# Class tokens of a ViT block: value and output projections divided into two column groups

## The chip, the cores and the metric

The kernel runs on one core of one Trainium2 chip. The metric is the device time of one execution in microseconds (us), as the median of several executions. Everything is fp32. TensorE (PE) multiplies, and each `pe.matmul` of this kernel shows up in the trace as two weight loads and two matmul passes, so that a count of "x4" stands for two matmuls in the source. VectorE (DVE) and ScalarE (ACT) move results out of PSUM, GpSimd (POOL) takes roots and builds part of a decision tree, and SyncE (SP) issues most DMAs.

## The reference, cut to what matters

64 images are cut into 16 patches each, and a class token is put in front (17 tokens an image, 192 features). One transformer block follows: attention with 12 heads of 16, then a "fast feed-forward" over a tree of 21 nodes.

```python
h = patches(x) @ W + b + pos_emb                      # (64, 16, 192)
h = concatenate([broadcast(cls_tok), h], axis=1)      # (64, 17, 192)
n = layernorm(h)
q, k, v = split(n @ w_qkv.T + b_qkv)
h = h + softmax(q * 16**-0.5 @ k.T + 1.0) @ v @ w_out.T + b_out
n = layernorm(h)
logits = n @ weights_in.T                             # (64, 17, 21)
# from the root: node -> 2*node + 1 + (logit > 0), ten times;
# gelu of each visited logit is the weight of a row of weights_out
h = h + coeff @ weights_out
```

## The kernel before, in words

Patch tokens are worked in four stages s = 0 to 3 of 16 images (256 tokens, two tiles of 128). The 64 class tokens, all equal before attention, form one more tile of 64 rows (`TILES` = 8, the ninth tile). Each engine runs a list of calls written out by hand, in strict order, tied together by semaphores. There is no planner: what stands earlier in an engine's list runs earlier.

TensorE's list begins with warm-up matmuls, the patch projections (`project_first`, `project_second`, `project_patches`, L741 to L766) and transposes. Then come `cls_values` (L800 to L806), `values(0)` (L817), `keys(0)`, `queries(0)` (L834, L843), and so on for the other stages; scores (L854), transposed probabilities (`turn_probs`, L870), `attend` (L882, L895), transposed outputs (`turn_outputs`, L900, L910) and the output projections (`project_out`, `project_last`, L915).

**Value projection of the class tokens.** `cls_values` multiplies the normalised class tokens (96 features at a time, c = 0 and 1, 64 tokens) by `wvx`, which holds 192 value columns and, behind them, 21 columns for the tree's logits: E = 213 columns, into partitions 0 to 63 of PSUM bank 1. On DVE `copy_vcls` (L559 to L564) reads it: columns 0 to 95 and 96 to 191 are mixed into `vcls`, the last 21 are scaled into `hx`. SP stores `vcls` (L236) and spreads it into the value tile `vd`. The lists around it are `project_patches(2)` before and `values(0)` behind on PE, and `add_pos(2)` before and `norm(1)` behind on DVE.

**Output projection of the class tokens.** `project_cls` (L931 to L936) comes after `project_last(1)`: again 64 tokens by 213 columns, into bank 5. It waits for the second-last residual (`h2_added`, four). On DVE, after `residual_last(1)` (L621) and its statistics (L495), `cls_residual` (L625) adds the result to `hx` in one instruction. Behind it on DVE come statistics (L495, L500, L504), then a root on POOL (L291), the scaled logits (L639) and, with the tree's path between them, the coefficients of groups 1 and 2 (L647). PE meanwhile runs `carry` (L950, residual rows into PSUM), `tree_out(0)` (L960), two more carries, two single idle matmuls (L739) and the transposes `turn_coef(1)` and `turn_coef(2)` (L943). Each transpose waits for its coefficients, and `tree_out(1)` and `tree_out(2)` (L960) end PE's list. `carry(0)` waits for `residual_last(1)`, `carry(3)` for `cls_residual`. Last come copies to `fin` and the stores.

**Column groups already in use.** `attend` writes four matmuls side by side, each of 32 tokens, to partitions 32j to 32j + 31 of one bank, with the same 102 rows of the array; `scores` does so too.

Of the kernel before, what the change touches and what calls it, by code (L numbers as in the profile page):

```python
# [5 lines left out]
B, NP, D, PD = 64, 16, 192, 768  # L6
NT = NP + 1
H, HD = 12, 16
NODES = 21
# [3 lines left out]
P = 128  # L13
# [4 lines left out]
C = D // 2  # L18
# [7 lines left out]
TILES = B * NP // P  # L26
ALLT = TILES + 1
# [3 lines left out]
E = D + NODES  # L31
VW = C + HC
TF = 32
WARM = 8
CONSTS = 7
HB16 = SB // 2
# [2 lines left out]
def vit_block(nc, first_in, x_in, posb, w_qkv, w_out_in, bvo, cls_tok, w_node, small_in, out_patch, out_cls):  # L39
    fp32 = mybir.dt.float32  # L40
    ALU = mybir.AluOpType
# [8 lines left out]
    with ctx:  # L50
        def sb(name, shape):
            return ctx.enter_context(nc.sbuf_tensor(name, shape, fp32))

        def sem(name):
            return ctx.enter_context(nc.semaphore(name))
# [8 lines left out]
        wvx = sb("wvx", [C + 1, 2, E])  # L64
        wox = sb("wox", [C + 1, 2, E])
# [12 lines left out]
        hx = sb("hx", [P, ALLT, E])  # L78
        h2x = sb("h2x", [P, ALLT, E])
# [7 lines left out]
        std = sb("std", [P, ALLT])  # L87
# [3 lines left out]
        hnT = sb("hnT", [C + 1, 2, ST * TOK + B])  # L91
# [6 lines left out]
        vcls = sb("vcls", [B, 2, C])  # L98
        halfof = sb("halfof", [B, 2])
# [8 lines left out]
        oTc = sb("oTc", [C + 1, 2, B])  # L108
        lgs = sb("lgs", [P, ALLT, NODES])
        gel = sb("gel", [P, ALLT, TF])  # L110
        side = sb("side", [P, ALLT, NI, 2])
        path = sb("path", [P, ALLT, TF])
        ends = sb("ends", [P, ALLT])
        coef = sb("coef", [P, ALLT, TF])
        cT = sb("cT", [P, 3, P])
# [6 lines left out]
        vclsB, w2B = ps[:, 1], ps[:, 5]  # L122
# [8 lines left out]
        clsoB = ps[:, 5, 0:E]  # L131
# [26 lines left out]
        winc_ready, w2_copied, vcls_copied, kda_ready = sem("winc_ready"), sem("w2_copied"), sem("vcls_copied"), sem("kda_ready")  # L158
        dif_ready, att_ready, h2_added, ve2_ready = sem("dif_ready"), sem("att_ready"), sem("h2_added"), sem("ve2_ready")
# [15 lines left out]
        CLS = TOK  # L175
# [12 lines left out]
        def tree_path(eng, after, g, between=None):  # L188
# [7 lines left out]
            def down(parents, a, n):  # L196
                return eng.tensor_tensor(path[:, T, 2 * a + 1:2 * (a + n) + 1].rearrange("p t (n e) -> p t n e", e=2),
                                         parents.unsqueeze(3).to_broadcast([P, nt, n, 2]),
                                         side[:, T, a:a + n], ALU.mult)
# [5 lines left out]
            after(down(path[:, T, 7:NI], 7, NI - 7))  # L205
            eng.tensor_copy(path[:, T, NODES:TF - 1], path[:, T, NI:NODES - 1])
            after(eng.tensor_scalar(ends[:, T], ends[:, T], -1.0, 6.0, ALU.mult, ALU.add))
            return eng.tensor_tensor(path[:, T, TF - 1], ends[:, T], path[:, T, NODES - 2], ALU.subtract)

# [5 lines left out]
        def _(sp):  # L215
# [38 lines left out]
            sp.dma_start(x_sb[:, 2], x_in[2]).then_inc(in_x[3], 16)  # L254
            for i in range(P // TF):
                sp.dma_start(wn[TF * i:TF * (i + 1)], w_node[0:TF]).then_inc(in_wnode, 16)
# [228 lines left out]
        def _(dve):  # L485
            steps = [0]

            def after(ins):
                steps[0] += 1
                ins.then_inc(dve_step, 1)  # L490
                dve.wait_ge(dve_step, steps[0])
# [67 lines left out]
            def copy_vcls():  # L559
                dve.wait_ge(pe_vcls, 1)  # L560
                dve.wait_ge(std_ready, 2)
                after(dve.tensor_scalar(vcls[:, 0], vclsB[0:B, 0:C], halfof[:, 0:1], None, ALU.mult))
                dve.scalar_tensor_tensor(out=vcls[:, 1], in0=vclsB[0:B, C:D], scalar=halfof[:, 1:2], in1=vcls[:, 0], op0=ALU.mult, op1=ALU.add)
                dve.tensor_scalar(hx[0:B, TILES, D:E], vclsB[0:B, D:E], std[0:B, TILES:ALLT], None, ALU.mult).then_inc(vcls_copied, 1)  # L564

            def copy_values(s):
                dve.wait_ge(pe_v, s + 1)
# [54 lines left out]

            def cls_residual():
                dve.wait_ge(pe_oc, 1)
                dve.tensor_tensor(h2x[0:B, TILES], clsoB[0:B], hx[0:B, TILES], ALU.add).then_inc(h2_added, 1)  # L625

            def statistics2(s):
                dve.wait_ge(h2_added, s + 1)
# [43 lines left out]
            center_weights()  # L672
            add_pos(2)
            copy_vcls()
            norm(1)
            copy_values(0)
# [44 lines left out]
            residual_last(1)  # L721
            sums_last(1)
            cls_residual()
            after(sums_last(2))
            spreads((6, 7, TILES), mv2, ve2, ve2_ready)
# [10 lines left out]
        def _(pe):  # L736
            def idle_matmuls(n, bank=idleB):
                for _ in range(n):
                    pe.matmul(bank, idle[:], idle[:], start=True, stop=True)  # L739

            def project_first():  # L741
                for i, (a, b) in enumerate(FIRST):
                    pe.wait_ge(in_first[i], 16)
                    for k in range(a, b):
                        for t in range(2):
                            last = pe.matmul(embedB[0][:, t], patches[0][:, k, t:TOK:2], wtok[:, k], start=(k == 0), stop=(k == KC - 1))  # L746
                last.then_inc(pe_h, 1)
# [52 lines left out]
            def cls_values():  # L800
                pe.wait_ge(in_wvx, 32)
                pe.wait_ge(winc_ready, 1)
                pe.wait_ge(hcT_copied, 1)
                for c in range(2):
                    last = pe.matmul(vclsB[0:B, 0:E], hnT[0:C + c, c, CLS:CLS + B], wvx[0:C + c, c], start=(c == 0), stop=(c == 1))  # L805
                last.then_inc(pe_vcls, 1)  # L806

            def turn_hn(s):
# [122 lines left out]
            def project_cls():  # L931
                pe.wait_ge(oT_copied, 2 * ST)
                pe.wait_ge(h2_added, ST)
                for c in range(2):
                    last = pe.matmul(clsoB[0:B], oTc[0:C + c, c], wox[0:C + c, c], start=(c == 0), stop=(c == 1))  # L935
                last.then_inc(pe_oc, 1)  # L936

            def turn_coef(g):
# [26 lines left out]
            pe.wait_ge(idle_set, 1)  # L965
            idle_matmuls(WARM)
            project_first()
# [4 lines left out]
            turn_cls()  # L972
            project_patches(2)
            cls_values()
            values(0)
            keys(0)
# [47 lines left out]
            turn_coef(0)  # L1024
            project_last(1)
            project_cls()
            carry(0, 2, ST + 1)
            carry(1, 3, ST + 1)
# [60 lines left out]
```

## Time and profile before

| | |
|---|---|
| median of 3 executions | 81.07 us (80.58, 81.07, 81.35) |
| the profiled execution | 80.62 us |
| its span, first to last instruction | 78.8 us |
| PE busy | 73.4 us (93%) |
| DVE, ACT, POOL busy | 47.4, 36.2, 14.1 us |
| mean granted TensorE clock | 0.984 |

The profiled execution's 80.62 us is its span of 78.8 us and 1.82 us around it. A PE matmul's time in the trace is that from its start to its modelled end, so matmuls overlap; what one takes from the engine is the distance from its start to the next one's. "PEld" is a weight load, which overlaps matmuls. "issue" is idle time that the profile shows no waiting for. Where a row says "x4", its two times are the start of the first and the time until the end of the last.

### The profile page before, as it was taken

The page shows a single profiled execution, that of the slowest core. Times are in us where ns is not written, and L with a number is a line of the kernel's source. Part 1 is how long each engine was busy: PE and PEld are TensorE (multiplying, and loading weights), DVE is VectorE, ACT ScalarE, POOL GpSimd, SP SyncE. Part 2 cuts the span into 40 slices and gives each one's busy share as a digit, 9 for nine tenths or more (in the row PEclk, how much of TensorE's full clock was granted, in tenths as well). Part 3 has the DMA queues.
Part 4 walks back from the last instruction along what each step waited for, and adds up shares of the span by engine and source line. Part 5 has one row for each costly group of instructions (what it writes and reads, how often), then busy time and mean ns, then how long its engine had stood idle before and what let it go on. Part 6 is the DMA issues. An engine that isn't in the chain of part 4 may idle for free.

```text
span 78.8 us, 2476 instructions
## 1 busy us (share of the span) xinstructions
PE 73.4 (93%) x1009; PEld 63.6 (81%) x1009; DVE 47.4 (60%) x142; ACT 36.2 (46%) x83; POOL 14.1 (18%) x46
## 2 busy tenths in 40 slices
PE   4997999999999999999999999999999999999900
PEld 4996999896989999889877899879987789586500
DVE  4700198923889061897678558786295976997020
ACT  0002999700006905807941963277767554217500
POOL 2000007040006104000000000000032840862060
PEclk9999999999999999999999999999999999999985
DMA  2899999940031440124440002035363000000664
GB/s 17 273 418 321 307 328 322 336 130 0 2 111 19 42 45 7 32 80 41 45 116 6 8 0 90 18 36 59 32 60 33 0 0 0 0 8 0 145 152 127
DMA packets 17614, 7.42 MB, mean 94 GB/s; under 512 B 14194, under 2 KB 16740, under 8 KB 17604
## 3 DMA queue, kind: packets, MB, share of 16 engines
q1 hardware_dynamic: 16116, 4.86, 28.7%
q10 hardware_dynamic: 1408, 2.26, 8.9%
q0 software_dynamic: 80, 0.15, 0.8%
q8 instruction: 8, 0.13, 0.7%
q14 instruction: 2, 0.02, 0.1%
HBM read 5.62 MB, written 1.65 MB: 92 GB/s over the span
## 4 chain that ended last, share of the span: by engine, by line
PE 85%; DMA 7%; POOL 1%; ACT 1%; POOLq 1%; SPq 0%; issue 0%
PE ps L831 14%; PE ps L765 10%; PE ps L895 9%; PE ps L825 8%; PE ps L915 8%; DMA first<-first_in 7%; PE ps L866 6%; PE ps L879 5%; PE ps L910 5%; PE ps L754 5%; PE ps L746 4%; PE ps L950 4%; PE ps L814 2%; PE ps L960 1%; PE ps L935 1%; PE ps L805 1%
## 5 line engine op out<-in xcount | busy, mean ns | idle before, releaser
L831 PE MATMUL ps<-hnT,wqk 96*128 96x256 f32 (+3 forms) x48 | 11.5, 383 | 0.0
L831 PEld LDWEIGHTS ps<-hnT,wqk 96*128 96x128 f32 (+1 forms) x48 | 8.8, 190 | 1.4 <-issue 0.3
L370 ACT ACTIVATE kdb<-ps,small 64x256 f32<-64x256 f32 x16 | 6.2, 465 | 7.8 <-PE ps L831 7.8
L765 PE MATMUL ps<-first,x_sb 128*128 128x192 f32 x48 | 8.2, 328 | 0.0
L291 POOL TENSOR_TENSOR rstd<-ve,mhalf 128x2 f32<-128x2 f32 (+1 forms) x4 | 3.0, 744 | 28.1 <-DVE ve L504 28.1
L765 PEld LDWEIGHTS ps<-first,x_sb 128*128 128x128 f32 x48 | 7.8, 197 | 0.1
L282 POOL TENSOR_TENSOR rstd<-ve,mhalf 128x2 f32<-128x2 f32 (+1 forms) x5 | 3.4, 682 | 24.0 <-DVE ve L504 24.0
L895 PE MATMUL ps<-vd,pT 102*32 102x102 f32 x256 | 7.3, 254 | 0.0
L915 PE MATMUL ps<-wox,oT 96*128 96x213 f32 (+1 forms) x32 | 6.8, 350 | 0.0
L397 ACT ACTIVATE oT<-ps 96x256 f32<-96x256 f32 x8 | 5.1, 641 | 3.6 <-PE ps L910 3.6
L392 ACT ACTIVATE pT<-ps 102x512 f32<-102x512 f32 x8 | 4.8, 597 | 4.1 <-PE ps L879 3.4
L825 PE MATMUL ps<-wvx,hnT 96*128 96x213 f32 (+1 forms) x32 | 6.6, 350 | 0.0
L895 PEld LDWEIGHTS ps<-vd,pT 102*32 102x32 f32 x256 | 5.5, 110 | 1.4 <-issue 1.2
L360 ACT ACTIVATE hnT<-ps 96x512 f32<-96x512 f32 x4 | 2.4, 591 | 9.3 <-PE ps L814 9.2
L825 PEld LDWEIGHTS ps<-wvx,hnT 96*128 96x128 f32 (+1 forms) x32 | 5.7, 189 | 0.6 <-issue 0.5
L915 PEld LDWEIGHTS ps<-wox,oT 96*128 96x128 f32 (+1 forms) x32 | 5.5, 190 | 0.4 <-ACT oTc L398 0.2
L596 DVE TENSOR_REDUCE smax<-ps 128x48 f32<-128x816 f32 x4 | 4.0, 1006 | 2.8 <-PE ps L866 2.8
L739 PE MATMUL ps<-idle 128*128 128x128 f32 x20 | 4.6, 402 | 1.0 <-DVE idle L653 1.0
L348 ACT ACTIVATE vd<-idle 102x3072 f32<-102x3072 f32 x2 | 5.4, 2766 | 0.0
L532 DVE TENSOR_TENSOR hx<-ps,posbias 128x384 f32<-128x384 f32 x4 | 2.2, 554 | 5.3 <-PE ps L765 5.3
L588 DVE TENSOR_TENSOR kda<-ps,mask 128x512 f32<-128x512 f32 x8 | 5.1, 683 | 0.5 <-PE ps L831 0.5
L739 PEld LDWEIGHTS ps<-idle 128*128 128x128 f32 x20 | 4.1, 302 | 1.3 <-DVE idle L653 1.0
(118 smaller groups left out, 134.9 us busy)
## 6 DMA issues: line engine op xcount, KB each, us to landing
x_sb<-x_in ACTq DMA_DIRECT2D x1, 768.0 KB, 9.9
x_sb<-x_in SPq DMA_DIRECT2D x1, 768.0 KB, 12.0
v_scratch<-v_sb SPq DMA_DIRECT2D x4, 192.0 KB, 2.0
vd<-v_scratch SPq DMA_DIRECT2D x24, 32.0 KB, 2.8
out_patch<-fin SPq DMA_DIRECT2D x6, 96.0 KB, 2.3
first<-first_in SPq DMA_DIRECT2D x1, 448.0 KB, 5.3
first<-first_in ACTq DMA_DIRECT2D x1, 448.0 KB, 6.0
x_sb<-x_in SPq DMA_DIRECT2D x1, 384.0 KB, 7.4
```

The lines of the kernel that those rows point to most:

```text
L348: sc.activation(vd[:, i, :, 0:C], idle[0:KR, 0:C].unsqueeze(1).to_broadcast([KR, 2 * SB, C]), ACT.Copy).then_inc(vd_zero, 1)
L370: sc.activation(patch_places(kdb[:, s, n]), by_image(qbB[64:P, 0:TOK]), ACT.Copy, scale=mask[0:64, n:n + 1])
L392: sc.activation(pT[:, i], pTB[i][0:KR].rearrange("p (g q) -> p g q", g=4), ACT.Copy).then_inc(pT_copied, 1)
L397: sc.activation(oT[0:C, :, s, i].rearrange("p c n b -> p c b n"), src[:, :, :, 1:NT], ACT.Copy)
L588: last = dve.tensor_tensor(kda[:, s].rearrange("p h (t b n) -> p h t b n", t=2, n=NT)[:, :, t, :, 1:], by_image(kaB[:, 0:TOK])[:, t].unsqu ...
L739: pe.matmul(bank, idle[:], idle[:], start=True, stop=True)
L765: last = pe.matmul(embedB[s][:, t], patches[s][:, k, t:TOK:2], wtok[:, k], start=(k == 0), stop=(k == KC - 1))
L825: last = pe.matmul(valB[:, t], hnT[0:C + c, c, tokens(s) + t * P:tokens(s) + (t + 1) * P], wvx[0:C + c, c], start=(c == 0), stop=(c == 1))
L831: last = pe.matmul(dst[:, 0:n], wqk[0:C + c, c, col * P:(col + 1) * P], hnT[0:C + c, c, tokens(s):tokens(s) + n], start=(c == 0), stop=(c ...
L866: last = pe.matmul(scB[32 * j:32 * j + 32, q, g * QH * NT:(g + 1) * QH * NT], queries_at[base:base + 64, s, a:a + 32], keys_at[base:base + ...
L895: last = pe.matmul(attB[i][32 * j:32 * j + 32, 2 * g + c], pT[:, i, 2 * g + c, 32 * j:32 * j + 32], vd[:, s % 2, 4 * (4 * g + j) + 2 * c + i],
L915: last = pe.matmul(dst, oT[0:C + c, c, s, t].rearrange("p n b -> p (n b)"), wox[0:C + c, c], start=(c == 0), stop=(c == 1))
```

## The change

The product of 64 tokens by 213 columns is computed as two products of about half the columns. One is written to PSUM partitions 0 to 63, the other to partitions 64 to 127 of the same bank, so that they use two different groups of 64 columns of the array. Both use the same token weights, which are now loaded twice. The value projection is cut into 96 and 117 columns, the output projection into 107 and 106. `copy_vcls` keeps its three instructions and reads two of them from the upper partitions. `cls_residual` becomes two instructions.

```diff
+CUT = ((0, 107), (107, E - 107))
@@ copy_vcls
                 after(dve.tensor_scalar(vcls[:, 0], vclsB[0:B, 0:C], halfof[:, 0:1], None, ALU.mult))
-                dve.scalar_tensor_tensor(out=vcls[:, 1], in0=vclsB[0:B, C:D], scalar=halfof[:, 1:2], in1=vcls[:, 0], op0=ALU.mult, op1=ALU.add)
-                dve.tensor_scalar(hx[0:B, TILES, D:E], vclsB[0:B, D:E], std[0:B, TILES:ALLT], None, ALU.mult).then_inc(vcls_copied, 1)
+                dve.scalar_tensor_tensor(out=vcls[:, 1], in0=vclsB[64:P, 0:C], scalar=halfof[:, 1:2], in1=vcls[:, 0], op0=ALU.mult, op1=ALU.add)
+                dve.tensor_scalar(hx[0:B, TILES, D:E], vclsB[64:P, C:C + NODES], std[0:B, TILES:ALLT], None, ALU.mult).then_inc(vcls_copied, 1)
@@ cls_residual
                 dve.wait_ge(pe_oc, 1)
-                dve.tensor_tensor(h2x[0:B, TILES], clsoB[0:B], hx[0:B, TILES], ALU.add).then_inc(h2_added, 1)
+                for u, (a, n) in enumerate(CUT):
+                    last = dve.tensor_tensor(h2x[0:B, TILES, a:a + n], clsoB[64 * u:64 * u + 64, 0:n], hx[0:B, TILES, a:a + n], ALU.add)
+                last.then_inc(h2_added, 1)
@@ cls_values
                 for c in range(2):
-                    last = pe.matmul(vclsB[0:B, 0:E], hnT[0:C + c, c, CLS:CLS + B], wvx[0:C + c, c], start=(c == 0), stop=(c == 1))
+                    for u, (a, n) in enumerate(((0, C), (C, E - C))):
+                        last = pe.matmul(vclsB[64 * u:64 * u + 64, 0:n], hnT[0:C + c, c, CLS:CLS + B], wvx[0:C + c, c, a:a + n], start=(c == 0), stop=(c == 1))
@@ project_cls
                 for c in range(2):
-                    last = pe.matmul(clsoB[0:B], oTc[0:C + c, c], wox[0:C + c, c], start=(c == 0), stop=(c == 1))
+                    for u, (a, n) in enumerate(CUT):
+                        last = pe.matmul(clsoB[64 * u:64 * u + 64, 0:n], oTc[0:C + c, c], wox[0:C + c, c, a:a + n], start=(c == 0), stop=(c == 1))
```

## Rows read from the trace of the kernel before

**Rows 1.** Busy time by stretch: start and end, length, busy us (instructions), granted clock, DMA share, GB/s.

```profile
18.60:66.00 47.40, 47.40 (x854) 1.00 0.24 37
```

**Rows 2.** Chain of work that ended last, pieces: start us, us, what.

```profile
18.74 0.87 PE ps L805 x4
...
21.25 2.61 PE ps L831 x12
...
40.32 2.75 PE ps L831 x12
...
68.26 0.91 PE ps L935 x4
```

**Rows 3.** Timeline of PE and PEld, value projection and around: start us, us, engine line, operation.

```profile
18.67 0.94 PE L805 MATMUL ps<-wvx,hnT 96*64 96x213 f32 x4
18.91 0.14 PEld L805 LDWEIGHTS ps<-wvx,hnT 97*64 97x64 f32 x1
19.54 1.38 PEld L825 LDWEIGHTS ps<-wvx,hnT 96*128 96x128 f32 x8 [0.31 <-issue]
```

**Rows 4.** Timeline of PE, one `attend`: its first four matmuls, and all of it.

```profile
44.76 0.29 PE L895 MATMUL ps<-vd,pT 102*32 102x102 f32 x4
...
44.76 0.91 PE L895 MATMUL ps<-vd,pT 102*32 102x102 f32 x32
```

**Rows 5.** Groups by shape: operands, count, busy us, mean ns, idle before.

```profile
L895 PE MATMUL ps<-vd,pT 102*32 102x102 f32 x256 | 7.3, 254 | 0.0
...
L831 PE MATMUL ps<-hnT,wqk 97*128 97x256 f32 x18 | 5.4, 379 | 0.0
...
L805 PE MATMUL ps<-wvx,hnT 97*64 97x213 f32 x2 | 0.5, 342 | 0.0
```

**Rows 6.** DVE around the class tokens' values, timeline.

```profile
18.78 0.56 DVE L532 TENSOR_TENSOR hx<-ps,posbias 128x384 f32<-128x384 f32 x1 [2.49 <-PE ps L765]
19.65 0.31 DVE L562 TENSOR_SCALAR vcls<-ps,halfof 64x96 f32<-64x96 f32 x1 [0.31 <-PE ps L805]
19.99 0.31 DVE L563 SCALAR_TENSOR_TENSOR vcls<-ps,halfof,vcls 64x96 f32<-64x96 f32 x1
20.23 0.22 DVE L564 TENSOR_SCALAR hx<-ps,std 64x21 f32<-64x21 f32 x1
```

**Rows 7.** SP's value loads from its timeline, and the matmuls that wait for the last of them.

```profile
50.53 8.38 SPq L232 DMA_DIRECT2D vd<-v_scratch  x12
...
DMA to landing us min/median/max: 2.5/2.8/3.3
...
61.72 0.68 PEld L895 LDWEIGHTS ps<-vd,pT 102*32 102x32 f32 x32 [0.18 <-issue]
```

**Rows 8.** DVE at the output projection, timeline.

```profile
68.15 0.36 DVE L495 BATCH_NORM_STATS2 stats<-h2x 128x6 f32<-128x192 f32 x1
68.43 0.36 DVE L621 TENSOR_TENSOR h2x<-ps,hx 128x213 f32<-128x213 f32 x1
68.83 0.36 DVE L495 BATCH_NORM_STATS2 stats<-h2x 128x6 f32<-128x192 f32 x1
69.21 0.37 DVE L625 TENSOR_TENSOR h2x<-ps,hx 64x213 f32<-64x213 f32 x1
```

**Rows 9.** The residual's longer form, from the groups by shape.

```profile
L617 DVE TENSOR_TENSOR h2x<-ps,hx 128x426 f32<-128x426 f32 x3 | 1.8, 602 | 2.5 <-PE ps L915 2.5
```

**Rows 10.** PE, PEld and DVE from the output projection to the last coefficients, timeline.

```profile
69.10 1.27 PEld L950 LDWEIGHTS ps<-h2x,small 128*128 128x128 f32 x8 [0.31 <-DVE h2x L621]
...
71.69 0.22 DVE L647 TENSOR_TENSOR coef<-gel,path 128x64 f32<-128x64 f32 x1
...
72.00 0.11 PEld L943 LDWEIGHTS ps<-small,coef 128*64 128x64 f32 x1
...
72.59 0.26 DVE L647 TENSOR_TENSOR coef<-gel,path 128x96 f32<-128x96 f32 x1
...
73.00 0.13 PEld L943 LDWEIGHTS ps<-small,coef 128*96 128x96 f32 x1
```

## The prediction

> **What bounds the kernel now.** I read four views. The busy time by stretch comes first: between 18.60 and 66.00 us PE is busy for all of 47.40 us, with the clock granted in full, 2.4 GHz [rows 1]. The chain of waits agrees: from the value projection to the output projection it stays on PE, piece behind piece [rows 2]. In this stretch a microsecond that leaves PE's list is a microsecond of the end, as long as the engines that feed PE are themselves paced by PE. One small stall of PE can be seen there: twelve passes of L831 take 2.61 us at 21.25 and 2.75 us at 40.32 [rows 2]. Third, the timelines of the two places show the present cost: 0.94 us from the first start to the last end of the value projection [rows 3], 0.91 us of the output projection [rows 2]. Fourth, the timeline behind 68 us shows DVE and PE close together: carries wait for L621, transposes for coefficients [rows 10]. There a gain on PE alone is not a gain of the end.
>
> **Edit 1, value projection on PE.** It removes 4 passes of 213 columns and adds 4 of 96 and 4 of 117, with 4 more weight loads. Do two column groups run side by side? The nearest rows are those of `attend`, which writes four groups of 32 columns into one bank: four passes lie within 0.29 us where one takes 0.254, so they start about 0.01 us apart, and all 32 are over in 0.91 us [rows 4, 5]. The last starts at 0.91 - 0.25 = 0.66, which is 7 distances between 8 rounds: 94 ns each. The time per column, from passes of 102 and 256 columns, is (379 - 254) / 154 = 0.81 ns [rows 5]. So a round of 102 columns costs 83 ns of streaming and 11 more; over seven distances that is 0.08 us of start-up. The present form gives the same start-up: (0.94 - 0.34) = 0.60 us for three distances, of which 3 x 213 x 0.81 = 0.52 [rows 3, 5]. For the wider half of 117 columns: 3 x 117 x 0.81 = 0.28, start-up 0.08, partner 0.01, last pass 254 + 15 x 0.81 = 266 ns; in sum 0.64 us against 0.94. **PE gains 0.30 us.** The switch between array shapes (0.31 us idle of weight loads ahead of `values(0)` [rows 3]) is there before and after, since the halves are 64 wide like the whole; I cost it at nothing. The bounds are below, in the rivals.
>
> **Is it carried?** `values(0)`, `keys(0)` and what follows have no input of this product, so they move up. On DVE, L562 now waits 0.31 us for PE and the addition ahead of it ends at 19.34 [rows 6], so the three instructions also move up by up to 0.30 us. Their shapes do not change (0.31, 0.31, 0.22 us); two read the upper partitions, for which DVE has no row. I take no surcharge, and at worst the price of another such instruction each, 0.31 + 0.22, which would be hidden: behind `norm(1)` DVE waits for PE's values. SP's store of `vcls` is queued behind L564, and all value loads behind it on SP. Its tightest point is late: twelve loads are issued from 50.53 to 58.91, the last lands about 2.8 later, near 61.6, and `attend(3, 0)` begins at 61.72 [rows 7]. But these loads start when an earlier `attend` has freed the buffer, so they move with PE. Carried in full: 0.30 us.
>
> **Edit 2, output projection on PE.** By the same working with 107 columns: 0.26 + 0.08 + 0.01 + 0.26 = 0.61 us against 0.91, so `pe_oc` comes 0.30 us earlier. Who is waiting? On DVE, L621 starts 0.28 us behind the start of a statistics instruction of 0.36 us, with nothing to wait for; L625 starts 0.38 us behind one [rows 8]. So DVE waits 0.10 us for PE here, and 0.10 of the 0.30 helps it.
>
> **Edit 2, DVE.** One addition of 213 columns (0.37 us) becomes two. From 602 ns at 426 columns and 372 at 213 the time is 1.08 ns a column [rows 8, 9], so one of 107 takes 257 ns. Neighbours with no wait between them overlap by 0.07 us (L563 lasts 0.31 and the next starts 0.24 behind it [rows 6]). The pair ends at (0.257 - 0.07) + 0.256 = 0.44 us instead of 0.37: 0.07 us lost. DVE's net is 0.10 - 0.07 = 0.03 us gained; without the overlap it would be 0.04 lost, and if a half cost as much as the whole, 0.20.
>
> **Edit 2, the tail.** PE is free 0.30 us earlier, but `carry(0)` waits for L621, which ends at 68.79; with the latency of a wait it may start near 68.85 instead of 69.10 [rows 8, 10]. So PE can be 0.25 us early. It then meets the coefficients: `turn_coef(1)` starts at 72.00, 0.09 us behind the end of its coefficients at 71.91; `turn_coef(2)` at 73.00, 0.15 us behind 72.85 [rows 10]. With coefficients 0.03 us earlier and about 0.04 us of latency the first can start at 71.92, a gain of 0.08, and the second keeps its distance of 1.00 us on PE, which leaves it at 72.92, still behind its coefficients (72.82 + 0.04). What comes behind (copy, `tree_out`, last addition, stores) hangs on that. **The end gains 0.08 us.** What is late next is POOL's root and DVE's path, no longer PE.
>
> **Sum.** 0.30 + 0.08 = 0.38 us. Against the profiled execution, 80.62 us (span 78.8 and 1.82 around it), this gives 80.24 us. That execution lies 0.45 us below the median of 81.07; on the median it gives 80.69. I name 80.6 us, 0.6% less. About 1% (0.8 us) is what a measurement of this kernel can tell from no change, with three runs 0.77 us apart; so the forecast is "within 1%".
>
> **A rule that speaks against it.** In the value projection a weight load runs from 18.91 to 19.05 while the pass that began at 18.90 is in flight, on the same 96 rows [rows 3]; in `attend` 32 loads and 32 passes share 0.91 us [rows 4]. The Trainium skill, "TensorE: Matmul & The Clock Gate", section "Part 3: Packing small matmuls", says that a weight load overlaps matmuls in flight only when its row group differs. Here the two halves have the same rows, so by that rule all eight loads would be exposed. This trace speaks against it.
>
> **Rivals.**
>
> *A, as worked out:* 80.24 on the profiled execution, 80.6 on the median. Chance 0.72.
>
> *B, slower: the column groups do not run side by side.* Groups 64 wide are not in the trace as a pair. If the eight passes stream one behind the other or their loads are exposed, the 0.94 us stays, or grows by the exposed loads. A bound for a load is the time per column of a pass, 64 x 0.81 = 0.05 us; eight of them over passes in pairs give 8 x 0.05 + 0.64 = 1.04, 0.10 more than now, at either place. DVE then loses its 0.07 as well. Price: 0.10 + 0.10 + 0.07 = 0.27 us, 80.9 on the profiled execution and 81.3 on the median. It decides where the second half's first pass starts 0.1 us or more behind the first half's. Against it stand the rows of `attend`. Chance 0.09. This is also the case in which the change does not do what it says. By the rule cited from the Trainium skill ("TensorE: Matmul & The Clock Gate", Part 3) it would come out this way; the trace, as said, is against it.
>
> *C, the gain is made and swallowed.* Something not paced by PE ends last before 66 us, most likely the last value load at 61.6, 0.1 us ahead of its use. Then edit 1 brings 0.0 to 0.1 and the tail 0.08: 80.5, on the median 80.9. Against it: those loads are released by PE. Chance 0.11.
>
> *D, more than worked out.* The stall of 0.14 us at L831 [rows 2] goes, the start-up is shared and the tail yields all of PE's 0.25: 0.35 + 0.14 + 0.25 = 0.74 us, 79.9, on the median 80.3. Chance 0.08.
>
> **Numbers.** The range reaches from D on the profiled execution, 79.9, to B on the median, 81.3; outside it lie DVE costs above their bounds and executions at the edge of the spread. Faster by over 1% needs 0.8 us: D with some spread in favour, or A with 0.4 us of spread, 0.17. Slower by over 1% needs B and as much spread against it, 0.05. Within 1%: 0.78.
>
> **What would show it.** On PE: at the value projection eight passes in about 0.64 us, their starts in pairs 0.01 us apart; `values(0)` starting 0.30 us earlier in relation to the last pass of the patch projection; the same distances behind. On DVE: L562 about 0.3 us closer behind the addition; the first half of the residual 0.28 us behind the start of the statistics, with no wait; two additions of about 0.26 us, starting 0.19 us apart. In the tail: `turn_coef(1)` some 0.04 us behind its coefficients, where it had 0.09. The prediction is wrong in its first step if the halves start one behind the other, in its second if PE has a new idle between 20 and 66 us, in its third if the additions take over 0.3 us each.

## The result and the profile after

| | before | changed |
|---|---|---|
| median of 20 executions each | 81.16 us (80.58 to 81.84) | 80.72 us (80.22 to 81.46) |
| ratio | | 0.9947, 95% interval 0.9922 to 0.9971 |
| span of the profiled execution | 78.8 us | 78.6 us |
| PE, DVE busy | 73.4, 47.4 us | 73.0, 47.4 us |

The change makes the kernel 0.44 us faster, 0.5%. The forecast was 0.38 us and 80.6 us. Here and below, ratios leave out the few executions that lie over 1.5% above the fastest of their kernel, and medians hold all.

The chain of waits of the changed kernel (start us, us, what) has the pieces of [rows 2]:

```profile
18.89 0.55 PE ps L809 x8
...
21.09 2.61 PE ps L835 x12
...
40.16 2.75 PE ps L835 x12
...
68.12 0.59 PE ps L940 x8
68.71 1.56 PE ps L955 x8
```

The value projection takes 0.55 us of the chain where it took 0.87, and the output projection 0.59 where it took 0.91: 0.32 us each. (From the first pass of the value projection to the first pass of `values(0)` the traces have 0.866 and 0.554 us, which is 0.31.) In between nothing moved: from the piece at 21.09 to the output projection it is 47.03 us, before 68.26 - 21.25 = 47.01 [rows 2]. The stall in the piece of 2.75 us is still there. Between 18.60 and 66.00 us PE is busy throughout, as in [rows 1] (passes overlap in this count, so a stall as short as that does not show in it):

```profile
18.60:66.00 47.40, 47.40 (x861) 1.00 0.24 37
```

Absolute times of the two traces can't be compared directly: in the changed kernel's execution the patch projection ended 0.15 us later (18.89 against 18.74), ahead of the first edit. So distances within a trace are compared here.

PE and its weight loads at the value projection, from two narrow windows of the timeline and one wider (answering to [rows 3]):

```profile
18.82 0.32 PE L809 MATMUL ps<-wvx,hnT 96*64 96x96 f32 x2
...
18.82 0.62 PE L809 MATMUL ps<-wvx,hnT 96*64 96x96 f32 x8
...
18.82 0.40 PEld L809 LDWEIGHTS ps<-wvx,hnT 96*64 96x64 f32 x8 [0.22 <-issue]
19.37 0.30 PEld L829 LDWEIGHTS ps<-wvx,hnT 96*128 96x128 f32 x2 [0.15 <-issue]
```

Two passes lie within 0.32 us, of which one alone lasts 0.32 at this place: they run side by side, their starts 0.01 us apart. Only the first two start as a pair. Each half then goes on at its own pace: the last pass of 96 columns starts at 19.12 and the last of 117 at 19.18. All eight are over in 0.62 us (forecast 0.64) where four took 0.94. All eight weight loads lie within 0.40 us of the same stretch, while passes on the same rows are in flight.

DVE at both places (answering to [rows 6, 8]):

```profile
18.93 0.56 DVE L533 TENSOR_TENSOR hx<-ps,posbias 128x384 f32<-128x384 f32 x1 [2.56 <-PE ps L768]
19.48 0.31 DVE L563 TENSOR_SCALAR vcls<-ps,halfof 64x96 f32<-64x96 f32 x1
19.83 0.32 DVE L564 SCALAR_TENSOR_TENSOR vcls<-ps,halfof,vcls 64x96 f32<-64x96 f32 x1
20.07 0.24 DVE L565 TENSOR_SCALAR hx<-ps,std 64x21 f32<-64x21 f32 x1
...
68.68 0.36 DVE L496 BATCH_NORM_STATS2 stats<-h2x 128x6 f32<-128x192 f32 x1
68.96 0.24 DVE L627 TENSOR_TENSOR h2x<-ps,hx 64x107 f32<-64x107 f32 x1
...
69.22 0.27 DVE L627 TENSOR_TENSOR h2x<-ps,hx 64x106 f32<-64x106 f32 x1
69.52 0.35 DVE L496 BATCH_NORM_STATS2 stats<-h2x 64x6 f32<-64x192 f32 x1
```

The idle of 0.31 us ahead of L562 is gone. The two instructions that now read the upper partitions last 0.01 us longer each (0.319 and 0.236 against 0.309 and 0.224). The first addition starts 0.28 us behind the start of the statistics, with no wait, as forecast. The second starts 0.26 us behind the first, not 0.19: that was not forecast. The pair ends 0.53 us after its start, not 0.44.

The tail (answering to [rows 10]), PE's weight loads and DVE's coefficients:

```profile
68.70 0.46 PEld L955 LDWEIGHTS ps<-h2x,small 128*128 128x128 f32 x3 [0.20 <-DVE h2x L622]
...
71.60 0.22 DVE L650 TENSOR_TENSOR coef<-gel,path 128x64 f32<-128x64 f32 x1
...
71.87 0.11 PEld L948 LDWEIGHTS ps<-small,coef 128*64 128x64 f32 x1 [0.19 <-DVE coef L650]
...
72.50 0.26 DVE L650 TENSOR_TENSOR coef<-gel,path 128x96 f32<-128x96 f32 x1
...
72.82 0.12 PEld L948 LDWEIGHTS ps<-small,coef 128*96 128x96 f32 x1
```

`turn_coef(1)` now has an idle that coefficients end: PE waits for DVE. How far PE was behind DVE is read from the transpose's pass, since its weight load can run under the idle matmuls ahead of it: before, the load starts at 72.00 [rows 10], the pass at 72.11. The pass in the kernel before, and in the changed kernel:

```profile
72.11 0.27 PE L943 MATMUL ps<-small,coef 128*64 128x128 f32 x1
```

```profile
71.88 0.30 PE L948 MATMUL ps<-small,coef 128*64 128x128 f32 x1
```

From the start of the output projection, the coefficients end at 71.82 - 68.12 = 3.70 us, where it was 71.91 - 68.26 = 3.65 [rows 2, 10]. DVE is 0.05 us later by this measure, not 0.03 earlier, and still the tail is shorter: the pass followed its coefficients by 0.20 us (72.11 - 71.91) and now follows them by 0.055 (71.88 - 71.82). DVE's last addition, the one that writes `fin`, starts 6.61 us behind the output projection, before 6.68. That is 0.07 us of the end, forecast 0.08.

### The profile page after: what moved, and what is told of

It reads as the page before. It is cut to its first block, busy times and chain, and to the rows that moved or that the text cites. A ratio compares the mean times of both kernels' runs of the same rounds, so it can differ in the third digit from the quotient of the medians.

```text
span 78.6 us, 2493 instructions
## 1 busy us (share of the span) xinstructions
PE 73.0 (93%) x1017; PEld 63.5 (81%) x1017; DVE 47.4 (60%) x143; ACT 36.1 (46%) x83; POOL 14.1 (18%) x46
## 4 chain that ended last, share of the span: by engine, by line
PE 85%; DMA 7%; POOL 1%; ACT 1%; POOLq 1%; SPq 0%; issue 0%
PE ps L835 14%; PE ps L768 10%; PE ps L899 9%; PE ps L829 8%; PE ps L919 8%; DMA first<-first_in 7%; PE ps L870 6%; PE ps L883 5%; PE ps L914 5%; PE ps L757 5%; PE ps L749 4%; PE ps L955 4%; PE ps L818 2%; PE ps L965 1%; POOL out_patch L213 1%; PE ps L742 1%
## 5 line engine op out<-in xcount | busy, mean ns | idle before, releaser
L386 ACT ACTIVATE ex<-dif 128x408 f32<-128x408 f32 x8 | 4.3, 540 | 1.8 <-PE ps L883 1.8
```

## The experiments

Nine kernels were measured. The edits are shown against the changed kernel, that of `best2` against `best`; the longer lines are cut ("..."). Ratios are to the kernel before, with 95% intervals.

### e1: the first edit alone

```diff
-                    for u, (a, n) in enumerate(CUT):
-                        last = pe.matmul(clsoB[64 * u:64 * u + 64, 0:n], oTc[0:C + c, c], wox[0:C + c, c, a:a + n], ...)
+                    last = pe.matmul(clsoB[0:B], oTc[0:C + c, c], wox[0:C + c, c], start=(c == 0), stop=(c == 1))
@@ cls_residual: one addition of 213 columns, as before
```

> Edit 1 alone: the value projection in two column groups, the output projection and its addition as before. My theory: the end gains what PE gains at this place, 0.31 us (trace of the changed kernel: last patch pass to first weight load of the next values, 1.12 us before, 0.81 after), and the tail from the output projection on keeps its old distances; ratio to before 0.996. Rival C (gain swallowed by something not paced by PE): the gain shows on PE at 19 us and is gone by 66 us, ratio 1.000.

Measured: 0.9963 (0.9928 to 0.9999), median 80.76 us. The chain of waits has the gain at the value projection:

```profile
18.83 0.55 PE ps L807 x8
```

In the tail all distances are those of the kernel before: the addition starts 0.945 us behind the start of the output projection (before 0.944), the last addition 6.67 (6.68). So the first edit is 0.30 us of the 0.44 by its ratio, with an interval from 0.01 to 0.58 us, and 0.31 on PE in the trace.

### e2: the second edit alone

```diff
-                    for u, (a, n) in enumerate(((0, C), (C, E - C))):
-                        last = pe.matmul(vclsB[64 * u:64 * u + 64, 0:n], hnT[0:C + c, c, CLS:CLS + B], wvx[0:C + c, c, a:a + n], ...)
+                    last = pe.matmul(vclsB[0:B, 0:E], hnT[0:C + c, c, CLS:CLS + B], wvx[0:C + c, c], start=(c == 0), stop=(c == 1))
@@ copy_vcls: reads columns 0 to 212 of the lower partitions, as before
```

> Edit 2 alone: the output projection in two column groups and two additions, the value projection as before. My theory: PE frees 0.35 us there, DVE starts its additions 0.10 us earlier and finishes them 0.05 us later than before, and the end gains 0.07 us, because the first coefficient transpose starts right behind its coefficients; ratio 0.999. Rival (PE gain counts in full): 0.25 to 0.35 us, ratio 0.996. Rival (the second addition makes DVE later and this decides): 0.05 us slower, ratio 1.001.

Measured: 0.9981 (0.9943 to 1.002), median 80.77 us against 81.11. The interval holds both no change and the expectation. The trace decides: distances in the tail are the changed kernel's to 0.01 us (additions at 0.84 and 1.09, last addition at 6.61 us), with a value projection of 0.87 us ahead. Such distances repeat well: in the five traces with this output projection and this order of additions (changed kernel, `e2`, `f1`, `c1`, `n1`) the last addition comes at 6.608 to 6.612 us. PE's 0.32 us at this place is worth 0.07 us of the end. That the two rivals are out is read from the trace; the ratio alone would allow either.

### s1: halves in the same column group

Both halves go to partitions 0 to 63, at columns a to a + n of the bank, the half as the outer loop. At the output projection:

```diff
-                for c in range(2):
-                    for u, (a, n) in enumerate(CUT):
-                        last = pe.matmul(clsoB[64 * u:64 * u + 64, 0:n], oTc[0:C + c, c], wox[0:C + c, c, a:a + n], ...)
+                for a, n in CUT:
+                    for c in range(2):
+                        last = pe.matmul(clsoB[0:B, a:a + n], oTc[0:C + c, c], wox[0:C + c, c, a:a + n], ...)
@@ cls_values and both readers likewise
```

> Both products divided into the same halves, but both halves on partitions 0 to 63, so in one column group, one half after the other. If it is the side-by-side work that gains (my theory), PE is no faster here than before: the eight passes take about as long as four of 213 columns, 0.94 us at the value projection and 0.91 at the output projection, perhaps 0.02 more. If instead shorter passes were enough for the gain, about 0.6 us. On DVE the two additions both read partitions 0 to 63: if only a change of partitions keeps two of them from overlapping, the second starts 0.17 to 0.19 us behind the first; if any two additions of this kind don't overlap, about 0.25.

Measured: one execution of 80.95 us. The chain of waits, and DVE's pair of additions (a timeline window):

```profile
18.91 0.88 PE ps L809 x8
...
68.60 0.92 PE ps L940 x8
```

```profile
69.56 0.26 DVE L627 TENSOR_TENSOR h2x<-ps,hx 64x107 f32<-64x107 f32 x1
...
69.56 0.44 DVE L627 TENSOR_TENSOR h2x<-ps,hx 64x107 f32<-64x107 f32 x2
```

Eight shorter passes one after the other take 0.88 and 0.92 us, 0.01 more than four long ones. The gain comes from the side-by-side work alone: `f1` below has the same order of halves and differs in the column group. On DVE the second addition starts 0.19 us behind the first (0.44 - 0.25): two that read the same partitions do overlap, as the prediction had assumed of all.

### d2: the upper half added first

```diff
-                for u, (a, n) in enumerate(CUT):
+                for u, (a, n) in reversed(list(enumerate(CUT))):
```

> The changed kernel with the two additions in the other order: upper partitions (columns 107 to 212) first, lower partitions second. In the changed kernel the second addition starts 0.258 us behind the first (0.244 us long), not overlapped. Theory a: DVE doesn't overlap an instruction that reads PSUM partitions 64 to 127 into 0 to 63 with one before it that reads straight; then here the second starts 0.19 us behind the first (0.27 - 0.08), and the pair ends 0.05 to 0.07 us earlier, unless the first now starts later by the same. Theory b: any two such additions of half width follow each other without overlap; then the distance stays about 0.26 to 0.28 us and nothing is gained.

Measured: 0.9942 (0.9904 to 0.9979). DVE's timeline:

```profile
68.68 0.36 DVE L496 BATCH_NORM_STATS2 stats<-h2x 128x6 f32<-128x192 f32 x1
69.05 0.54 DVE L627 TENSOR_TENSOR h2x<-ps,hx 64x106 f32<-64x106 f32 x2
```

Neither theory got it whole. The addition that reads the upper half now starts 0.37 us behind the statistics of 0.36 us, where the lower one started 0.28 behind them. The lower one then starts 0.28 us behind the upper one, which lasts 0.27. So the overlap of 0.08 us is lost twice, and the tail is 0.11 us longer than in the changed kernel (last addition at 6.72 us against 6.61). The ratio doesn't show this 0.11 us, which is 0.14% and within its interval. By the traces this order is the worse one.

### f1: the half as the outer loop

```diff
-                for c in range(2):
-                    for u, (a, n) in enumerate(((0, C), (C, E - C))):
+                for u, (a, n) in enumerate(((0, C), (C, E - C))):
+                    for c in range(2):
@@ project_cls likewise
```

> The changed kernel with the loops turned: first both matmuls of the lower half, then both of the upper half, at both places. If TensorE starts a pass of the other column group whatever stands ahead of it in its list, the time stays at 0.62 and 0.59 us. If passes start in the order of the list, the upper half can begin only when the last pass of the lower half has begun: 3 x 0.08 to 0.09 us later, so about 0.9 us in all at each place, and most of the gain is gone.

Measured: one execution of 80.81 us. The first two passes that start at the value projection, the six from the second on (a row is named by its first pass, here one of 117 columns), and the pieces of the chain:

```profile
19.25 0.33 PE L809 MATMUL ps<-wvx,hnT 96*64 96x96 f32 x2
...
19.27 0.53 PE L809 MATMUL ps<-wvx,hnT 96*64 96x117 f32 x6
```

```profile
19.32 0.56 PE ps L809 x8
...
68.54 0.59 PE ps L940 x8
```

The list has four passes of the lower half first, yet the second pass to start is one of 117 columns, so of the upper half, 0.01 us behind the first, and from there passes of 96 and 117 columns start in turn. The places take 0.56 and 0.59 us. In this trace TensorE starts passes of another column group ahead of earlier ones in its list.

### c1: the value projection three times

```diff
-                for c in range(2):
+                for c in (0, 1) * 3:
                     for u, (a, n) in enumerate(((0, C), (C, E - C))):
```

> The changed kernel with the value projection of the class tokens computed three times in a row, to the same place (only the last counts). Theory: everything on PE at 19 us reaches the end in full; two more sets of four rounds of 117 columns, 0.101 us each, are 0.81 us on PE, and the end is 0.8 us later than in the changed kernel: ratio to before 1.004 to 1.005. Rival C (slack between 19 and 66 us swallows changes at this place): the end moves by less than 0.4 us, ratio below 1.000.

Measured: 1.0054 (1.0016 to 1.0092), median 81.50 us. The chain has `18.86 1.36 PE ps L809 x22` (the chain names 22 passes; the trace has all 24), 0.81 us more than 0.55. The difference of the ratios, 1.0054 - 0.9947 = 0.0107, is 0.87 us. What is added at this place reaches the end in full, within the uncertainty of 0.4 us.

### best: 192 | 21 columns, the logits added late

```diff
-CUT = ((0, 107), (107, E - 107))
+CUT = ((0, D), (D, NODES))
-        clsoB = ps[:, 5, 0:E]
+        clsoB = ps[:, 7, 0:E]
@@ cls_residual, DVE
+                dve.tensor_tensor(h2x[0:B, TILES, 0:D], clsoB[0:B, 0:D], hx[0:B, TILES, 0:D], ALU.add).then_inc(h2_added, 1)
@@ behind spreads((6, 7, TILES), ...)
+                dve.tensor_tensor(h2x[0:B, TILES, D:E], clsoB[64:P, 0:NODES], hx[0:B, TILES, D:E], ALU.add).then_inc(dve_step, 1)
@@ project_cls
-                pe.wait_ge(h2_added, ST)
+                pe.wait_ge(cT_copied, 1)
```

(Cut: DVE's wait for the late addition behind `scale_logits(1)`.)

> Edit 1 kept; the output projection cut into 192 columns (lower partitions) and the 21 logit columns (upper), written to bank 7 instead of 5, so that it waits for the copy of the first coefficients and no longer for the second-last residual; DVE adds the 192 columns first and the 21 later, where it waits for POOL's root. My theory: the output projection ends 0.07 (21 columns fewer) and 0.08 (no wait) earlier than before, DVE's statistics come 0.12 us earlier, both transposes follow, and the end gains 0.12 to 0.15 us in the tail beside the 0.31 of edit 1: 0.45 us, ratio 0.9945 to before, 0.06 us or more better than the changed kernel. Rival: the late addition pushes the logits or the tree's path and takes back 0.15 us: then ratio 0.996 to 0.997.

Measured: 0.9944 (0.9904 to 0.9983), median 80.63 us. In DVE's and PE's timelines:

```profile
70.47 0.17 DVE L505 TENSOR_SCALAR ve<-mv 128x3 f32<-128x3 f32 x1
70.67 0.18 DVE L630 TENSOR_TENSOR h2x<-ps,hx 64x21 f32<-64x21 f32 x1
70.77 0.20 DVE L644 TENSOR_TENSOR lgs<-h2x,rstd 128x42 f32<-128x42 f32 x1
...
71.84 0.22 DVE L652 TENSOR_TENSOR coef<-gel,path 128x64 f32<-128x64 f32 x1
```

```profile
72.12 0.11 PEld L952 LDWEIGHTS ps<-small,coef 128*64 128x64 f32 x1
...
72.23 0.27 PE L952 MATMUL ps<-small,coef 128*64 128x128 f32 x1
```

Counted from the last pass of `project_last(1)`, which starts ahead of the edit, the output projection starts at 0.27 us instead of 0.38, and DVE's last addition at 6.90 us; before it was 7.06, in the changed kernel 6.99. So the tail gains 0.16 us where the second edit gained 0.07. The ratio can't tell 0.09 us. Now PE is behind: the transpose's pass starts 0.17 us past the end of the coefficients, 72.06, where the changed kernel has 0.055, and PE got there without idle. Two things changed at once here, the cut and the wait. The first addition of DVE starts no earlier than in the changed kernel (1.22 us behind that last pass in both), and the coefficients end 0.18 us earlier; PE's start gained 0.11 us. Which of the two bought the 0.09 us of tail was not separated.

### best2: best without one idle matmul

```diff
             carry(5, 1, ST + 2)
-            idle_matmuls(1, tailB)
             turn_coef(1)
```

> The version with the 192|21 cut in bank 7, without the single idle matmul ahead of the second coefficient transpose. In that version's trace the transposes start 0.18 and 0.23 us behind the end of their coefficients, so PE sets the tail. Theory: two passes of 0.11 us fall away on PE, the transposes follow their coefficients by about 0.05 to 0.1, and the end gains another 0.1 to 0.15 us: ratio to before 0.992 to 0.993. Rival: the PE's list has slack there from something else (the copy of the first result pair), and nothing moves: 0.994.

Measured: 0.9900 (0.9861 to 0.9940), median 80.44 us over 6 executions against 81.18. The second transpose now waits for its coefficients:

```profile
71.73 0.22 DVE L652 TENSOR_TENSOR coef<-gel,path 128x64 f32<-128x64 f32 x1
```

```profile
72.00 0.11 PEld L952 LDWEIGHTS ps<-small,coef 128*64 128x64 f32 x1 [0.23 <-DVE coef L652]
```

The last addition comes 6.81 us behind the last pass of `project_last(1)`, another 0.09 us, and 0.25 us ahead of the kernel before. It is the fastest version by its median. Its interval and the changed kernel's (0.9922 to 0.9971) overlap, and the ratios come from different sets of executions; that its tail is 0.18 us shorter than the changed kernel's is shown by the traces.

### n1: the changed kernel without that idle matmul

The edit of `best2`, made to the changed kernel.

> The changed kernel without the single idle matmul ahead of the second coefficient transpose, nothing else changed. In the changed kernel that transpose starts 0.055 us behind the end of its coefficients, so DVE sets it, and the third starts 0.13 behind. Theory: the second transpose stays where it is, the third moves by 0.05 us at most, and the end gains less than 0.05 us: ratio to before 0.994 to 0.995. Rival (PE sets the tail): 0.2 us and more, 0.992.

Measured: 0.9927 (0.9896 to 0.9958), median 80.59 us. From the start of the output projection, the transposes' passes start at 3.76 and 4.78 us, in the changed kernel at 3.76 and 4.78 (3.755 and 4.775), and the last addition at 6.61 in both. Nothing moved in the tail: there DVE sets the first of these transposes, and the second follows it by 1.02 us on PE. The ratio is 0.002 below the changed kernel's, inside both intervals, and no distance in the trace accounts for it.

### What the middle does from one execution to the next

The distance from the first pass of `values(0)` to the first of the output projection is untouched by all these edits. In the eleven profiled executions it is 48.64 to 48.87 us in nine, and 49.06 and 49.10 in `n1` and `best2`. The chain of waits of `best2` leaves PE there:

```profile
52.84 1.57 SPq L233
...
54.45 2.83 DMA vd<-v_scratch
57.29 0.14 issue
57.42 0.91 PE ps L903 x32
```

```profile
57.39 0.31 PEld L903 LDWEIGHTS ps<-vd,pT 102*32 102x32 f32 x13 [0.49 <-issue]
```

Twelve value loads are issued by SP from about 50.2 us on, six for stage 2 and six for stage 3. Most take 0.63 us of SP's queue, but in each of the eleven profiled executions one of those for stage 2 takes 0.97 to 1.57 us: 1.08 in the kernel before, 1.36 in the changed one, 1.57 in `best2`. There the sixth load lands at 57.29, and `attend(2, 0)` starts 0.13 us behind it. Its first pass is 0.54 us behind the pass ahead of it, where nine of the others have 0.20: PE lost 0.34 us. The changed kernel was at the same edge, with a landing at 57.10, a start at 57.24 and 0.01 us lost.

The same happens at the last load, which `attend(3, 0)` needs. In `n1`:

```profile
61.79 0.25 PE L899 MATMUL ps<-vd,pT 102*32 102x102 f32 x1 [0.24 <-ACT pT L393]
```

The view names ACT, but that copy is for the next `attend`: in the changed kernel it starts at 61.24 and lasts 0.60 us, and `attend(3, 0)` starts at 61.58. The last load of `n1` landed at 61.66, 0.13 us before the start. PE lost 0.31 us here, in `best2` 0.13 and in `e2` 0.08, each time with the start 0.13 to 0.14 us behind the landing. In the other eight the landing is 0.14 to 0.44 us ahead of the start, and nothing is lost; the 0.14 is that of the kernel before (61.58 to 61.72). So this wait is at the edge of costing time with or without the change.

Behind the last addition ten of the executions need 3.82 to 3.89 us to their end, and `e2` 4.38: its profiled 81.18 us are long for this reason.

## Why the prediction was right

**Edit 1 on PE.** Forecast 0.30 us, measured 0.32 (0.87 to 0.55 in the chain). The method, distances between rounds taken from `attend`'s groups of 32 columns, carried over to groups of 64: 0.64 us forecast, 0.62 measured. That the passes would start in pairs throughout was wrong and cost nothing: the two halves drift up to 0.06 us apart. `s1` shows that the cause is the side-by-side work and not the shorter passes, so rival B is out. Its second form was the rule of the Trainium skill ("TensorE: Matmul & The Clock Gate", "Part 3: Packing small matmuls") that weight loads on the same row group don't overlap matmuls in flight. The changed kernel's trace disagrees: eight loads within 0.40 us, on the same 96 or 97 rows as the passes of those 0.62 us.

**Carried to the end.** Right. `e1` puts its ratio at 0.9963, which is 0.30 us, and `c1` moved the end by 0.87 us for 0.81 us of PE. Rival C had named the right place all the same, the last value load. The loads are released by PE and move with it, so they do not swallow the gain; but they land so close to their use that in single executions (`best2`, `n1`, `e2`) PE stood for 0.08 to 0.34 us at a time.

**Edit 2, PE and DVE.** PE frees 0.32 us (forecast 0.30), and DVE starts 0.10 us earlier, both as worked out. The price of the two additions was mis-sized: 0.53 us for the pair, not 0.44. I had taken the overlap of 0.07 us for granted; `s1` has it (0.19 us apart), `d2` and the changed kernel don't. Of the terms of the forecast this one missed by most, and it turned the sign of DVE's net: 0.05 us lost instead of 0.03 gained, a value between the bounds given (0.04 lost without overlap, 0.20 if a half cost as much as the whole).

**Edit 2, the tail.** Forecast 0.08, measured 0.07 us: the mechanism was right, the agreement of the numbers is luck. The forecast read PE's lag behind DVE at `turn_coef(1)` from the weight load, 0.09 us, and let it shrink by 0.05, with coefficients 0.03 us earlier. The lag of the pass was 0.20 us and shrank to 0.055, a gain of 0.15, of which the later coefficients took back 0.05; another 0.03 was lost between this transpose and `turn_coef(2)`, 0.99 us behind it before and 1.02 now. `n1` shows that with this DVE time no more is to be had from PE. `best` and `best2` show that an earlier end of DVE's work, with a PE that is early enough, shortens the tail further.

**The sum.** 0.32 + 0.07 = 0.39 us in the traces, 0.44 by the medians, 0.43 by the ratio; 0.38 was forecast. The forecast's own sum on the median was 80.69 us; it named 80.6 without giving a reason for the difference. Rival D (0.74 us) did not come: the stall of 0.14 us at 40 us stayed.

## What to carry to other kernels

The product with 64 output rows used 64 columns of the array where its neighbours use 128 (`96*64` against `96*128` in the rows). Cutting its moving side in two and writing the halves to both partition halves took 0.32 us from each of two places of 0.9 us here, and in the one execution of `f1` the loop order didn't matter. What it is worth at the end has to be read at each place: where PE is the chain it counted in full (as far as the intervals of `e1` and `c1` can tell), where DVE is close behind it counted for a fifth, and there the reader of the halves cost more than it had before. A cut that gives the first reader all it needs and leaves the rest for later (192 | 21), together with an earlier start of the product and one idle matmul fewer, gave a tail 0.18 us shorter than the even cut; what each part brought was not measured apart.

## What the runs showed that I had not expected

- DVE loses the overlap of about 0.08 us between neighbouring instructions when one reads PSUM from the other partition half than the last instruction that read PSUM. Every row here fits this. Lost: the upper addition behind the lower (changed kernel, 0.26 us instead of 0.19 in `s1`), the upper one behind statistics that read SBUF, with a lower reader of PSUM before them (`d2`, 0.37 instead of 0.28), the lower behind the upper (`d2`, 0.28), and the late 21 columns (`best`, L630 0.20 behind L505 of 0.17). Kept: two readers of the lower half (`s1`), two of the upper (L565 0.24 behind L564 of 0.32), and an instruction on SBUF alone behind an upper reader (`best`, L644 0.10 behind L630 of 0.18). In the lost cases the second starts 0.01 to 0.03 us after the end of the first. No run varied this alone, so it is a pattern that fits and not a shown cause.
- TensorE started the upper half's first pass 0.01 us behind the lower half's, with three passes of the lower half ahead of it in the list (`f1`).
- One of SP's otherwise equal DMA issues took 0.97 to 1.57 us instead of 0.63 in each of the eleven profiled executions. In `best2` it made PE stand for 0.34 us, so it is part of the spread between executions. Its cause stays open, and taking the loads off this edge was not tried.
